# Two graph layers on one core: set-up, projection and the start of the message passes in one block

## The chip, the cores and the metric

The kernel runs on one core of a Trainium2 chip. Five engines work beside each other: TensorE (PE), VectorE (DVE), ScalarE (ACT), GpSimd (POOL) and SyncE (SP, which here only issues transfers). Each runs its own list of instructions in order and waits on semaphores. The metric is the time of one execution in microseconds (us).

## The reference

6250 nodes with 160 features (64 scalars, 32 vectors of three components) and 106250 edges, sorted by destination. Two layers follow each other, each with a residual; what the first one computes before the edges is the projection that this case is about:

```
h   = relu(layernorm(x))                       # per node
sc  = h @ sc_w * a,   t = h @ lin1_w * a       # "own" rows (192) and "table" rows (160), a = node_vec1
w   = silu(edge_scalars @ fc_w1) @ fc_w2       # per edge, 224 weights
mid = products of w, t[src] and edge_attr      # per edge
agg = segment_sum(mid, dst)                    # per node
x1  = x + gate(sc + agg @ lin2_w * a)
```

The second layer sums messages of its own over the same edges and then contracts the sums with each node's features (the update stage).

## The kernel before, in words

Edges are cut into 850 tiles of 125 (TE), five tiles to a group. The kernel is a row of blocks; a block ends when all engines have ended their lists, and only then does the next one begin.

1. `setup_stage` (L185): SP loads the destinations once by tile rows (`rows_i`, 85 partitions) and once transposed (`dst_i`, 125 partitions by 850), the sources (`src_i`, as large) and the edge attributes (`attr`, four times as large). POOL makes index patterns, DVE the identity matrices and zeros. DVE then finds each tile's lowest and highest destination, whether all tiles fit the fast scheme, and the number of passes; POOL reduces the verdict over the partitions (L237). Four small results go to DRAM and come back in other layouts (L215 to L227), `tile_min` as 125 copies; with them DVE places the edges (L279 to L283).
2. `project_stage` (L298): 50 blocks of 125 nodes in 10 chunks of five. SP loads x (three buffers), DVE takes the statistics, ACT normalizes, PE turns and multiplies, DVE scales the result into `rows_out` (two buffers, L393). SP's list for a chunk k (L340 to L350): two or three clears of the sum tables in DRAM, the load of chunk k + 3, then, when DVE has written the chunk, three stores (the table rows and two pieces of the own rows).
3. `fused_start` (L473): SP loads seven weights of the layer, POOL and DVE clear `agg_t`, `cross_in`, `maps` and smaller buffers, DVE packs the tiles' offsets into words (L511 to L525) and scales the weights (L532 to L538).
4. `fused_pass` (L541), in a loop over the number of passes, which is 1 for these edges: a step for every tile, in which POOL issues a gather of table rows (L684) and a scatter-add of the second layer's messages (L696), and PE, DVE and ACT compute the messages, sums and nodes. Its first DVE instruction is L718.
5. `update_stage`: the second layer's contraction.

Of the kernel before, what the change touches and what calls it, by code (L numbers as in the profile page):

```python
# [14 lines left out]
TE = 125  # L15
# [5 lines left out]
G = 5  # L21
# [50 lines left out]
def build(nc, a):  # L72
# [23 lines left out]
    with ExitStack() as top:  # L96
# [29 lines left out]
        with ExitStack() as edges:  # L126
# [16 lines left out]
            setup_stage(nc, a, d, e, sems, ident, ident_b, n_pass, N, T, passes_max)  # L143
            project_stage(nc, a, d, sb, ps, sems, ident, N, e["zeros"], cleared)

            with ExitStack() as layer:
                b = dict(
                    es=sb(layer, "es", [128, HIDA + HIDB]), hid=sb(layer, "hid", [128, HIDA + HIDB]),
                    fc1=sb(layer, "fc1", [128, 128]), fc2=sb(layer, "fc2", [128, 2, W5]),
                    w_s=sb(layer, "w_s", [128, S + V]), w_v=sb(layer, "w_v", [128, V]),  # L150
                    gathered=sb(layer, "gathered", [TE, BT, C]), hot=sb(layer, "hot", [TE, 2, G, 5, WIN]),
                    msg=sb(layer, "msg", [TE, MSGS, MSG]),
                    cross_in=sb(layer, "cross_in", [64, 2, 3, 3, GWIN]),
                    sum_s=sb(layer, "sum_s", [128, 2, GWIN]), sum_v=sb(layer, "sum_v", [128, 2, 3, GWIN]),
# [4 lines left out]
                    earlier=sb(layer, "earlier", [TE, G, TE]), before=sb(layer, "before", [TE, TE]),  # L159
                    spare=sb(layer, "spare", [TE, 1]), double=sb(layer, "double", [TE, G]),  # L160
# [5 lines left out]
                    node_w=sb(layer, "node_w1", [TE, N // TE]), m_s=sb(layer, "m_s", [S, 224]),  # L166
                    m_v=sb(layer, "m_v", [96, 480]), x=sb(layer, "x_mid", [TE, 2, C]), own=sb(layer, "own", [TE, 2, PRE]),
# [5 lines left out]
                    h_t=sb(layer, "h_t1", [96, 2, 2, TE]), maps=sb(layer, "maps", [TE, 2, MAPS * C]),  # L173
# [9 lines left out]


def setup_stage(nc, a, d, e, sems, ident, ident_b, n_pass, N, T, passes_max):  # L185

    q = sems("setup_", "iotas rows loaded chain found worst stored back")
    PG = T // BT
    with ExitStack() as ctx:
        def sb(name, shape, dt=F32):
            return ctx.enter_context(nc.sbuf_tensor(name, shape, dt))

        tile_min, drift_i = sb("tile_min", [TE, T]), sb("drift_i", [PG, 2], I32)
        drift, not_fast = sb("drift", [PG, 2]), sb("not_fast", [128, 1])  # L200
        dst_i, rows_i, rows = sb("dst_i", [TE, T], I32), sb("rows_i", [PG, BT, TE], I32), sb("rows", [PG, BT, TE])
        lo, hi, off, glo = sb("lo", [PG, 2, G]), sb("hi", [PG, 2, G]), sb("off", [PG, 2, G]), sb("glo", [PG, 2])
        misfit, worst, worst_all = sb("misfit", [128, 4 * G + 4]), sb("worst", [128, 1]), sb("worst_all", [128, 1])
        fits, passes_f = sb("fits", [128, 1]), sb("passes_f", [1, 1])
        diagonal, slots_i = sb("diagonal", [128, 128], I32), sb("slots_i", [TE, WIN], I32)
        with nc.Block() as block:
            @block.sync
            def _(sp):
                sp.dma_start(rows_i[:, :, :], a["dst"].rearrange("(p t e) -> p t e", p=PG, t=BT)).then_inc(q["rows"], 16)
                sp.dma_start(dst_i[:, :], a["dst_t"]).then_inc(q["loaded"], 16)  # L210
                sp.dma_start(e["src_i"][:, :], a["src_t"]).then_inc(q["loaded"], 16)
                sp.dma_start(e["attr"][:, :, :], a["attr_t"]).then_inc(q["loaded"], 16)

                sp.wait_ge(q["found"], 1)
                sp.dma_start(d["tile_min"].rearrange("(p t) -> p t", p=PG),  # L215
                             lo[:, :, :].rearrange("p h t -> p (h t)")).then_inc(q["stored"], 16)
                sp.dma_start(d["tile_off"].rearrange("(p t) -> p t", p=PG),
                             off[:, :, :].rearrange("p h t -> p (h t)")).then_inc(q["stored"], 16)
                sp.dma_start(d["group_min"].rearrange("(p h) -> p h", p=PG), glo[:, :]).then_inc(q["stored"], 16)
                sp.dma_start(d["fast"].rearrange("(p o) -> p o", p=1), fits[0:1, :]).then_inc(q["stored"], 16)  # L220
                sp.wait_ge(q["stored"], 64)
                sp.dma_start(tile_min[:, :], d["tile_min"].rearrange("(o t) -> o t", o=1).to_broadcast([TE, T])) \
                    .then_inc(q["back"], 16)
                sp.dma_start(e["tile_off"][:, :], d["tile_off"].rearrange("(o t) -> o t", o=1)).then_inc(q["back"], 16)
                sp.dma_start(e["group_min"][:, :], d["group_min"].rearrange("(o t) -> o t", o=1)) \
                    .then_inc(q["back"], 16)
                sp.dma_start(e["fast"][:, :], d["fast"].rearrange("(o t) -> o t", o=1).to_broadcast([128, 1])) \  # L227
                    .then_inc(q["back"], 16)
                sp.wait_ge(q["back"], 64)

            @block.gpsimd
            def _(pool):
                pool.iota(diagonal[:, :], [[-1, 128]], base=0, channel_multiplier=1).then_inc(q["iotas"], 1)
                pool.iota(slots_i[:, :], [[1, WIN]], base=0, channel_multiplier=0).then_inc(q["iotas"], 1)
                pool.iota(drift_i[:, :], [[1, 2]], base=0, channel_multiplier=2).then_inc(q["iotas"], 1)
                pool.wait_ge(q["worst"], 1)
                pool.partition_all_reduce(worst_all[:, :], worst[:, :], 128, bass.bass_isa.ReduceOp.max) \  # L237
                    .then_inc(q["worst"], 1)

            @block.vector  # L240
            def _(dve):
                chain = Chain(dve, q["chain"])
                dve.memset(e["zeros_b"][:, :], 0.0)
                dve.memset(e["zeros"][:, :], 0.0)
                dve.memset(misfit[:, :], 0.0)
                out_of_tile = misfit[0:PG, 0:2 * G].rearrange("p (h t) -> p h t", h=2)
                out_of_group = misfit[0:PG, 2 * G:4 * G].rearrange("p (h t) -> p h t", h=2)
                dve.wait_ge(q["iotas"], 3)
                dve.tensor_scalar(ident[:, :], diagonal[:, :], 0.0, None, ALU.is_equal)
                dve.tensor_scalar(ident_b[:, :], diagonal[:, :], 0.0, None, ALU.is_equal)  # L250
                dve.tensor_copy(e["slots"][:, :], slots_i[:, :])
                dve.wait_ge(q["rows"], 16)
                chain.step(dve.tensor_copy(rows[:, :, :], rows_i[:, :, :]))
                chain.wait()
                by_group = rows[:, :, :].rearrange("p (h t) e -> p h t e", h=2)
                dve.tensor_reduce(lo[:, :, :], by_group, AX.X, ALU.min)
                chain.step(dve.tensor_reduce(hi[:, :, :], by_group, AX.X, ALU.max))
                chain.wait()
                chain.step(dve.tensor_reduce(glo[:, :], lo[:, :, :], AX.X, ALU.min))
                chain.wait()  # L260
                dve.tensor_tensor(out_of_tile, hi[:, :, :], lo[:, :, :], ALU.subtract)
                dve.scalar_tensor_tensor(drift[:, :], drift_i[:, :], -float(N) / (T // G), glo[:, :], ALU.mult, ALU.add)
                chain.step(dve.tensor_tensor(off[:, :, :], lo[:, :, :], spread(glo[:, :], 2, G), ALU.subtract))
                chain.wait()
                dve.tensor_scalar(misfit[0:PG, 4 * G:4 * G + 2], drift[:, :], float(DRIFT), None, ALU.is_gt)
                dve.tensor_scalar(misfit[0:PG, 4 * G + 2:4 * G + 4], drift[:, :], -float(DRIFT), None, ALU.is_lt)
                dve.tensor_scalar(out_of_tile, out_of_tile, float(WIN - 1), None, ALU.is_gt)
                chain.step(dve.tensor_scalar(out_of_group, off[:, :, :], float(GWIN - WIN), None, ALU.is_gt))
                chain.wait()
                dve.tensor_reduce(worst[:, :], misfit[:, :], AX.X, ALU.max) \  # L270
                    .then_inc(q["worst"], 1)
                dve.wait_ge(q["worst"], 2)
# [9 lines left out]
                chain.wait()  # L282
                chain.step(dve.scalar_tensor_tensor(e["dst_f"][:, :], tile_min[:, :], not_fast[0:TE, :], e["dst_f"][:, :],  # L283
                                                    ALU.mult, ALU.add))
                chain.wait()


def by_component(ap):
# [1246 lines left out]
```

## Time and profile before

| | us |
|---|---|
| time before, median of 3 runs | 4803.62 (4802.13 to 4817.74) |
| the profiled execution | 4817.69 |
| its span, first to last instruction | 4815.8 |
| set-up: SP's first issue to the projection's first load | 0.76 to 37.49 |
| projection, to the start block's first DVE instruction | 37.49 to 210.68 |
| start block, to the pass's first DVE instruction | 210.68 to 229.24 |
| the pass: to POOL's last scatter-add | 229.24 to 3652.1 |

Busy shares over the whole span: PE 76%, POOL 71%, DVE 54%, ACT 23%. They are averages over stages with different limits, so the stages are read one by one: the windows give each engine's busy time in a stretch, the time line gives single instructions with the idle time ahead of them and what ended it, and a wait "<- DMA" names the transfer that came last. DMA share is the mean busy share of the 16 DMA engines. A time on SP's queue (SPq) is the time that the issue took, not the transfer.

### The profile page before, as it was taken

How to read it: one execution, taken by the hardware profiler on the slowest of the kernel's cores; microseconds unless marked ns; L12 is line 12 of the kernel's file. 1: busy time of each engine (PE TensorE's matmuls, PEld its weight loads, DVE VectorE, ACT ScalarE, POOL GpSimd, SP SyncE). 2: the span in 40 equal slices, each digit the busy share in tenths (PEclk: the TensorE clock that was granted, in tenths of full speed). 3: DMA queues.
4: the chain of work that ended last, by engine and by line, in shares of the span. 5: the costliest groups of instructions: out<-in, count | busy, mean ns of one | idle time of the engine just before them, and what ended most of it. 6: DMA issues, size and time to landing. Idle time of an engine off the chain costs nothing. (4 is left out here: it accounts for less than half of the span.)

```text
span 4815.8 us, 68818 instructions
## 1 busy us (share of the span) xinstructions
PE 3647.8 (76%) x17005; PEld 2285.6 (47%) x17174; DVE 2582.1 (54%) x6221; ACT 1106.9 (23%) x3338; POOL 3412.4 (71%) x2043
## 2 busy tenths in 40 slices
PE   4488777777777777777777777777653999999998
PEld 3266555555555555565555555565531222222222
DVE  3345444444444544444444544444422888888887
ACT  2113232233233222232322333233220000000000
POOL 0156888888888888888888888888775545555544
PEclk9988777777787877777777777777756999999999
DMA  3424555555555555555555555555553001011010
GB/s 120 133 61 92 96 94 89 93 94 98 91 95 90 95 92 97 91 91 94 94 95 90 95 90 98 94 94 89 88 83 66 21 22 42 21 30 34 22 33 5
DMA packets 690074, 374.42 MB, mean 78 GB/s; under 512 B 362131, under 2 KB 641414, under 8 KB 689575
## 3 DMA queue, kind: packets, MB, share of 16 engines
q0 software_dynamic: 421600, 138.91, 22.1%
q1 hardware_dynamic: 268100, 231.08, 19.7%
q8 instruction: 166, 2.72, 0.2%
q14 instruction: 208, 1.70, 0.1%
HBM read 238.25 MB, written 128.75 MB: 76 GB/s over the span
## 5 line engine op out<-in xcount | busy, mean ns | idle before, releaser
L696 POOL DMA_INDIRECT sums<-msg_late,idx_now x850 | 1733.6, 2040 | 294.7 <-issue 233.2
L684 POOL DMA_INDIRECT gathered<-table,src_i x850 | 1080.2, 1271 | 321.6 <-issue 214.7
L1055 PEld LDWEIGHTS acc<-hot,msg 125*96 125x96 f32 (+1 forms) x6800 | 931.8, 213 | 561.8 <-issue 549.0
L1055 PE MATMUL acc<-hot,msg 125*96 125x64 f32 (+1 forms) x6800 | 931.8, 293 | 244.5 <-issue 162.6
L749 DVE TENSOR_TENSOR msg<-w_ps,gathered 125x256 f32<-125x256 f32 x425 | 180.2, 424 | 1417.9 <-DMA gathered<-table,src_i 1078.2
L1254 POOL TENSOR_TENSOR half<-terms 125x1024 f32<-125x1024 f32 x150 | 352.0, 2347 | 502.9 <-DVE terms L1419 502.4
L952 ACT ACTIVATE msg_late<-msg_ps 125x160 f32<-125x160 f32 x850 | 255.3, 300 | 1925.8 <-PE msg_ps L1081 1527.4
L1081 PE MATMUL msg_ps<-window,turned_sb 80*125 80x160 f32 x1700 | 532.9, 404 | 87.1 <-ACT turned_sb L958 84.4
L1038 PE MATMUL w_ps<-fc,hid 128*125 128x448 f32 x850 | 557.8, 748 | 0.6 <-ACT hid L936 0.6
L1365 PE MATMUL total<-prod,w_ss 128*64 128x500 f32 (+1 forms) x832 | 425.9, 594 | 33.6 <-DVE prod L1442 28.4
L1074 PE MATMUL turned_ps<-same,hot_late 125*80 125x125 f32 x1700 | 403.3, 327 | 0.0
L1081 PEld LDWEIGHTS msg_ps<-window,turned_sb 80*125 80x125 f32 x1700 | 340.3, 246 | 110.2 <-ACT turned_sb L958 107.3
L753 DVE TENSOR_TENSOR msg<-w_ps,gathered 125x288 f32<-125x288 f32 x850 | 345.2, 448 | 0.0
L1442 DVE TENSOR_TENSOR prod<-rep,a_s 128x500 f32<-128x500 f32 (+1 forms) x416 | 267.6, 654 | 132.5 <-PE rep L1355 129.3
L1365 PE MATMUL total<-prod,w_vv 128*64 128x500 f32 (+1 forms) x624 | 318.2, 592 | 10.1 <-DVE prod L1442 9.7
L1074 PEld LDWEIGHTS turned_ps<-same,hot_late 125*80 125x80 f32 x1700 | 320.8, 193 | 4.6
L1442 DVE TENSOR_TENSOR prod<-rep,a_v 128x500 f32<-128x500 f32 (+1 forms) x312 | 202.2, 655 | 92.3 <-PE rep L1355 91.6
L958 ACT ACTIVATE turned_sb<-turned_ps 80x125 f32<-80x125 f32 x850 | 228.4, 269 | 32.1 <-PE turned_ps L1074 3.9
L1030 PE MATMUL hid_ps<-es,fc 128*128 128x375 f32 (+1 forms) x340 | 167.6, 584 | 88.4 <-DMA es<-in_edge_t 45.7
L1064 PE MATMUL hid_ps<-sum_s,w_s 128*96 128x64 f32 x340 | 72.6, 306 | 208.6 <-DVE sum_s L768 208.6
L1038 PEld LDWEIGHTS w_ps<-fc,hid 128*125 128x125 f32 x850 | 181.9, 253 | 54.4 <-issue 43.9
L1259 POOL TENSOR_TENSOR quarter<-half 125x512 f32<-125x512 f32 x150 | 192.8, 1285 | 11.8
(189 smaller groups left out, 4384.4 us busy)
## 6 DMA issues: line engine op xcount, KB each, us to landing
src_rows<-in_src SPq DMA_DIRECT2D x170, 305.2 KB
window<-maps SPq DMA_DIRECT2D x850, 50.0 KB
maps<-maps SPq DMA_DIRECT2D x50, 390.6 KB
es<-in_edge_t SPq DMA_DIRECT2D x85, 187.5 KB
gathered<-table,src_i POOLq DMA_INDIRECT x850, 3.7
sums<-msg_late,idx_now POOLq DMA_INDIRECT x850
sums<-zeros SPq DMA_DIRECT2D x24, 500.0 KB, 6.0
sums_in<-sums SPq DMA_DIRECT2D x36, 312.5 KB
```

Of the source, the lines that this page charges most:

```text
L684: pool.indirect_dma_start(gathered[:, n % BT, :], None, d["table0"][:, :], bass.IndirectOffsetOnAxis(ap=e["src_i"][:, n:n + 1], axis=0)) \
L696: pool.indirect_dma_start(d["sums1"][t % TABLES][:, :], bass.IndirectOffsetOnAxis(ap=e["idx_now"][:, g % 3, k:k + 1], axis=0), msg_late[:, ...
L753: dve.tensor_tensor(msg[:, to + t, 2 * S:MSG].rearrange("p (i w c) -> p i w c", i=3, w=3), spread(w[0:TE, pair % 2, t, 2 * S:W5].rearrange ...
L952: act.activation(msg_late[:, t % BT, :], msg_ps[0:TE, 0:C], ACT.Copy).then_inc(s["msg_out"], 1)
L958: act.activation(turned[:, t % 2, :], turned_ps[0:rows, 0:TE], ACT.Copy).then_inc(s["turned_out"], 1)
L1038: pe.matmul(w[0:TE, pair % 2, :, 0:W5], hid[:, TE * p:TE * p + TE], b["fc2"][:, :, :], start=True, stop=True).then_inc(s["w_mm"], 1)
L1055: mm = pe.matmul(acc[0:m, c, :, ds(off, WIN)], msg[:, n % MSGS, col:col + m], hot[:, g % 2, k, 1:5, :], start=False, stop=(k == G - 1), sk ...
L1074: pe.matmul(turned_ps[0:rows, 0:TE], hot_late[:, g % 2, k, :, :].rearrange("p n k -> p (n k)"), same[:, g % 2, k, :], start=True, stop=Tru ...
L1081: pe.matmul(msg_ps[0:TE, 0:C], turned[:, t % 2, :], window[:, t % BT, :], start=True, stop=True) \
L1254: pool.tensor_tensor(half[:, :, :], terms[:, i, :, 0, :], terms[:, i, :, 1, :], ALU.add) \
L1365: pe.matmul(total[0:S, 0:n], weight, prod[:, g % 3, 0:n], start=(h == 0), stop=(h == OPS - 1)) \
L1442: dve.tensor_tensor(prod[:, g % 3, 0:n], rep[:, g % 2, 0:n], other, ALU.mult).then_inc(q["prod"], 1)
```

## The change

Blocks 1 to 3 become one, `prepare_stage`. Its frame is the projection, with its order unchanged. SP issues the edge lists and the layer's weights behind the first three loads of x; ahead of chunk 2 it waits for the tile search and stores its four results, ahead of chunk 3 it waits for these stores and reads them back. DVE does the search, the placing of the edges, the packing of offsets, the scaling of weights and the clears between the outputs of single blocks j. POOL now clears `cross_in` and `maps` (DVE did) and both halves of `agg_t` (it did one). The steps `node_rows`, `lowest`, `highest`, `find_misfits`, `judge`, `place_edges`, `pack_offsets` and `layer_weights` hold the same instructions as before; new waits in them are on `rows` (node_rows), `edges` and `back` (place_edges) and `layer` (layer_weights). The buffers that the block fills for the pass are allocated ahead of it, those that only the pass uses behind it. The pass and the update stage are as they were.

```diff
-            setup_stage(nc, a, d, e, sems, ident, ident_b, n_pass, N, T, passes_max)
-            project_stage(nc, a, d, sb, ps, sems, ident, N, e["zeros"], cleared)
             with ExitStack() as layer:
                 b = dict(
...
+                    cross_in=sb(layer, "cross_in", [64, 2, 3, 3, GWIN]),
+                    sum_s=sb(layer, "sum_s", [128, 2, GWIN]), sum_v=sb(layer, "sum_v", [128, 2, 3, GWIN]),
...
+                prepare_stage(nc, a, d, sb, ps, sems, ident, ident_b, e, b, n_pass, cleared, N, T, passes_max)
+                b.update(
                     es=sb(layer, "es", [128, HIDA + HIDB]), hid=sb(layer, "hid", [128, HIDA + HIDB]),
...
-                fused_start(nc, a, d, sems, b, e, N, T)
...
             def _(sp):
...
                 load(1)
                 if K > 2:
                     load(2)
+                sp.dma_start(rows_i[:, :, :], a["dst"].rearrange("(p t e) -> p t e", p=PG, t=BT)).then_inc(q["rows"], 16)
+                sp.dma_start(dst_i[:, :], a["dst_t"]).then_inc(q["edges"], 16)
+                sp.dma_start(e["src_i"][:, :], a["src_t"]).then_inc(q["edges"], 16)
+                sp.dma_start(e["attr"][:, :, :], a["attr_t"]).then_inc(q["edges"], 16)
+                sp.dma_start(b["fc1"][:, :], a["fc1"]).then_inc(q["layer"], 16)
...
+                sp.dma_start(b["m_v"][:, :], a["m_v"]).then_inc(q["layer"], 16)
...
+                sp.wait_ge(q["zeroed"], 1)
                 sp.dma_start(d["maps1"][N:N + WIN, :, :], spread(zeros[0:WIN, 0:C], 1, MAPS)).then_inc(cleared, 16)
                 for k in range(K):
+                    if k == FIND_AT:
+                        sp.wait_ge(q["found"], 1)
+                        sp.dma_start(d["tile_min"].rearrange("(p t) -> p t", p=PG),
+                                     lo[:, :, :].rearrange("p h t -> p (h t)")).then_inc(q["tiles"], 16)
...
+                    if k == BACK_AT:
+                        sp.wait_ge(q["tiles"], 64)
+                        sp.dma_start(tile_min[:, :], d["tile_min"].rearrange("(o t) -> o t", o=1).to_broadcast([TE, T])) \
+                            .then_inc(q["back"], 16)
...
                     for piece in range(8 * TABLES * k // K, 8 * TABLES * (k + 1) // K):
                         clear(piece)
                     if k + 3 < K:
                         sp.wait_ge(q["h"], CB * (k + 1))
                         load(k + 3)
                     sp.wait_ge(q["out"], CB * (k + 1))
...
+            @block.gpsimd
+            def _(pool):
+                pool.iota(diagonal[:, :], [[-1, 128]], base=0, channel_multiplier=1).then_inc(q["iotas"], 1)
...
+                pool.memset(b["cross_in"][:, :, :, :, :], 0.0).then_inc(q["set"], 1)
+                pool.wait_ge(q["set"], 1)
+                pool.memset(b["maps"][:, :, :], 0.0).then_inc(q["set"], 1)
+                pool.wait_ge(q["set"], 2)
+                pool.wait_ge(q["worst"], 1)
+                pool.partition_all_reduce(worst_all[:, :], worst[:, :], 128, bass.bass_isa.ReduceOp.max) \
+                    .then_inc(q["worst"], 1)
+                pool.wait_ge(q["worst"], 2)
+                for k in range(2):
+                    pool.memset(e["agg_t"][:, k, :], 0.0).then_inc(q["set"], 1)
+                    pool.wait_ge(q["set"], 3 + k)
...
             def _(dve):
...
+                dve.memset(zeros[:, :], 0.0).then_inc(q["zeroed"], 1)
+                dve.wait_ge(q["iotas"], 5)
+                dve.tensor_scalar(ident[:, :], diagonal[:, :], 0.0, None, ALU.is_equal).then_inc(q["shaped"], 1)
                 statistics(0)
                 finish(0)
                 statistics(1)
...
                         if blk == 1 and k + 2 < K:
                             statistics(k + 2)
+                        if j == 2:
+                            dve.tensor_scalar(ident_b[:, :], diagonal[:, :], 0.0, None, ALU.is_equal)
+                            dve.tensor_copy(e["slots"][:, :], slots_i[:, :])
+                            dve.memset(e["zeros_b"][:, :], 0.0)
+                            chain.step(dve.memset(misfit[:, :], 0.0))
+                        if j == 3:
+                            node_rows()
+                        if j == 4:
+                            lowest()
+                        if j == 5:
+                            highest()
+                        if j == 7:
+                            find_misfits()
+                        if j == 9:
+                            judge()
+                        if j == late(22):
+                            place_edges()
+                        if j == late(23):
+                            pack_offsets()
+                        if j == late(24):
+                            layer_weights()
+                        if j == late(27):
+                            dve.memset(e["pass_base"][:, :], -float(WIN))
+                            dve.memset(b["sum_s"][:, :, :], 0.0)
+                            dve.memset(b["sum_v"][:, :, :, :], 0.0)
...
                 pe.wait_ge(q["weights"], 49)
+                pe.wait_ge(q["shaped"], 1)
```

## Rows read from the trace of the kernel before

**Rows 1.** Windows of the message passes: us, busy us of each engine, clock, DMA share, GB/s.
```profile
1200.00:2000.00 800.00, 584.10 (x3305) 463.06 (x3344) 384.00 (x1138) 233.55 (x724) 675.38 (x409) 0.76 0.54 93
```

**Rows 2.** POOL's gathers and scatter-adds: count, ns min/median/max, first and last start us.
```profile
L684 POOL DMA_INDIRECT gathered<-table,src_i x850: 1207/1237/2198, 230.1 to 3445.3; - x170
...
L696 POOL DMA_INDIRECT sums<-msg_late,idx_now x850: 1964/1994/2912, 412.4 to 3652.1; - x170
```

**Rows 3.** Time line of the start block: start us, us, instruction, idle before it.
```profile
210.68 0.06 DVE L504 MEMSET pass_base<- 128x1 f32 x1 [22.51 <-PEq L321]
...
218.62 5.35 POOL L498 MEMSET agg_t<- 96x6314 f32 x1
220.69 3.74 DVE L511 TENSOR_SCALAR tile_off_i<-tile_off,fast 1x850 int32<-1x850 f32 x1
224.35 0.28 DVE L512 TENSOR_SCALAR group_min<-group_min,fast 1x170 f32<-1x170 f32 x1
...
227.97 0.29 DVE L538 TENSOR_SCALAR m_v<-m_v 96x288 f32<-96x288 f32 x1
...
229.24 0.15 DVE L718 TENSOR_SCALAR pass_base<-pass_base 128x1 f32<-128x1 f32 x1 [0.97 <-PEq L483]
```

**Rows 4.** Time line from the set-up to the projection's first chunk.
```profile
0.76 0.38 SPq L209 DMA_DIRECT2D rows_i<-in_dst  x1
...
6.99 0.81 DVE L253 CAST rows<-rows_i 85x1250 f32<-85x1250 int32 x1 [4.43 <-DMA rows_i<-in_dst]
...
12.18 0.38 POOL L237 PARTITION_ALL_REDUCE worst_all<-worst  x1 [10.66 <-DVE worst L270]
...
26.34 0.60 DVE L279 CAST dst_f<-dst_i 125x850 f32<-125x850 int32 x1 [13.37 <-DMA attr<-in_attr_t]
...
35.70 0.15 DVE L281 TENSOR_SCALAR not_fast<-fast 128x1 f32<-128x1 f32 x1 [8.76 <-DMA fast<-fast_d]
...
37.49 0.28 SPq L325 DMA_DIRECT2D x_in<-in_x  x1
...
43.61 1.23 DVE L361 BATCH_NORM_STATS2 stats<-x_in 125x6 f32<-125x160 f32 x5 [6.61 <-DMA x_in<-in_x]
```

**Rows 5.** Time line of SP's queue in the projection.
```profile
122.53 4.49 SPq L347 DMA_DIRECT2D table<-rows_out  x1
127.07 3.58 SPq L348 DMA_DIRECT2D own<-rows_out  x1
...
134.58 4.05 SPq L336 DMA_DIRECT2D sums<-zeros  x2
...
154.18 4.17 SPq L347 DMA_DIRECT2D table<-rows_out  x1
```

**Rows 6.** Waits in the projection: us in total, times, longest.
```profile
DVE rows_out L393 <- DMA own<-rows_out: 35.7, 6, 6.7
```

**Rows 7.** Windows of 4 us from set-up, projection and start.
```profile
12.00:16.00 4.00, 0.00 (x0) 0.00 (x0) 0.34 (x3) 0.00 (x0) 0.38 (x1) 1.00 0.32 136
...
52.00:56.00 4.00, 4.00 (x12) 2.46 (x11) 0.83 (x2) 3.40 (x10) 0.00 (x0) 1.00 0.33 111
56.00:60.00 4.00, 4.00 (x12) 2.68 (x12) 2.48 (x13) 0.58 (x2) 0.00 (x0) 1.00 0.14 40
60.00:64.00 4.00, 2.65 (x9) 1.43 (x7) 1.43 (x4) 0.81 (x3) 0.00 (x0) 1.00 0.02 6
...
212.00:216.00 4.00, 0.00 (x0) 0.00 (x0) 2.45 (x3) 0.00 (x0) 0.00 (x0) 1.00 0.58 143
```

**Rows 8.** DMA issues of the first 330 us: KB each.
```profile
attr<-in_attr_t SPq DMA_DIRECT2D x1, 1660.2 KB
...
rows_i<-in_dst SPq DMA_DIRECT2D x1, 415.0 KB
```

**Rows 9.** Windows of the first 120 us of the passes.
```profile
230.00:260.00 30.00, 21.05 (x116) 14.24 (x118) 13.38 (x43) 4.67 (x13) 24.14 (x20) 1.00 0.34 83
...
320.00:350.00 30.00, 25.88 (x126) 19.45 (x127) 13.32 (x48) 6.45 (x17) 12.12 (x10) 0.67 0.20 50
```

More of the change, by code:

```diff
@@ L182, in build @@
         update_stage(nc, a, d, sb, ps, sems, zeros_b, ident, N)
[L185 to L272, printed above, removed]
-                dve.tensor_scalar(fits[:, :], worst_all[:, :], -1.0, 1.0, ALU.mult, ALU.add)
-                chain.step(dve.tensor_scalar(passes_f[:, :], worst_all[0:1, :], float(passes_max - 1 + LATER), 1.0,
-                                             ALU.mult, ALU.add))
-                chain.wait()
-                dve.tensor_copy(n_pass[:, :], passes_f[:, :]).then_inc(q["found"], 1)
-                dve.wait_ge(q["loaded"], 48)
-                chain.step(dve.tensor_copy(e["dst_f"][:, :], dst_i[:, :]))
-                dve.wait_ge(q["back"], 64)
-                chain.step(dve.tensor_scalar(not_fast[:, :], e["fast"][:, :], -1.0, None, ALU.mult))
[L282 to L285, printed above, removed]
@@ L295, in node_blocks, with prepare_stage @@
     return ap.rearrange("(k b p) f -> p k b f", b=CB, p=TE)
-def project_stage(nc, a, d, sb_in, ps_in, sems, ident, N, zeros, cleared):
-    q = sems("proj_", "loaded0 loaded1 loaded2 weights stats aggr var std inv normed h turned h_t mm out stored0 stored1")
-    BLOCKS, K = N // TE, N // (TE * CB)
+def prepare_stage(nc, a, d, sb_in, ps_in, sems, ident, ident_b, e, b, n_pass, cleared, N, T, passes_max):
+    q = sems("prep_", "loaded0 loaded1 loaded2 weights stats aggr var std inv normed h turned h_t mm out stored0 stored1 "
+                      "iotas shaped zeroed set rows edges layer found worst tiles back chain late")
+    BLOCKS, K, PG, NG = N // TE, N // (TE * CB), T // BT, T // G
     ROW = C + PRE
+    zeros = e["zeros"]
     with ExitStack() as ctx:
@@ L310, in project_stage @@
         h_t = sb_in(ctx, "h_t", [96, 3, 2, TE])
[L311 removed]
+        rows_out = sb_in(ctx, "rows_out", [TE, 2, CB, ROW])
         w_s, w_v = sb_in(ctx, "w_s0", [S, S + 96]), sb_in(ctx, "w_v0", [96, 192])
         node_w = sb_in(ctx, "node_w", [TE, N // TE])
+        tile_min, drift_i = sb_in(ctx, "tile_min", [TE, T]), sb_in(ctx, "drift_i", [PG, 2], I32)
+        drift, not_fast = sb_in(ctx, "drift", [PG, 2]), sb_in(ctx, "not_fast", [128, 1])
+        dst_i, rows_i = sb_in(ctx, "dst_i", [TE, T], I32), sb_in(ctx, "rows_i", [PG, BT, TE], I32)
+        rows = sb_in(ctx, "rows", [PG, BT, TE])
+        lo, hi = sb_in(ctx, "lo", [PG, 2, G]), sb_in(ctx, "hi", [PG, 2, G])
+        off, glo = sb_in(ctx, "off", [PG, 2, G]), sb_in(ctx, "glo", [PG, 2])
+        misfit, worst = sb_in(ctx, "misfit", [128, 4 * G + 4]), sb_in(ctx, "worst", [128, 1])
+        worst_all, fits = sb_in(ctx, "worst_all", [128, 1]), sb_in(ctx, "fits", [128, 1])
+        passes_f = sb_in(ctx, "passes_f", [1, 1])
+        diagonal, slots_i = sb_in(ctx, "diagonal", [128, 128], I32), sb_in(ctx, "slots_i", [TE, WIN], I32)
+        order, number = sb_in(ctx, "order", [TE, TE], I32), sb_in(ctx, "number", [TE, 1], I32)
+        tile_off_i = sb_in(ctx, "tile_off_i", [1, T], I32)
+        packed_parts = sb_in(ctx, "packed_parts", [1, 2, NG], I32)
         turned, out = ps_in(ctx, "turned", [128, 4, 512]), ps_in(ctx, "proj", [128, 4, 512])
@@ L377, in finish, with node_rows, lowest, highest @@
                                              ALU.mult, ALU.mult).then_inc(q["normed"], 1)
+                def node_rows():
+                    dve.wait_ge(q["rows"], 16)
+                    chain.step(dve.tensor_copy(rows[:, :, :], rows_i[:, :, :]))
+                def lowest():
+                    chain.wait()
+                    chain.step(dve.tensor_reduce(lo[:, :, :], by_group, AX.X, ALU.min))
+                def highest():
+                    chain.step(dve.tensor_reduce(hi[:, :, :], by_group, AX.X, ALU.max))
@@ new lines, in find_misfits @@
+                def find_misfits():
+                    chain.wait()
+                    chain.step(dve.tensor_reduce(glo[:, :], lo[:, :, :], AX.X, ALU.min))
+                    chain.wait()
+                    dve.tensor_tensor(out_of_tile, hi[:, :, :], lo[:, :, :], ALU.subtract)
+                    dve.scalar_tensor_tensor(drift[:, :], drift_i[:, :], -float(N) / (T // G), glo[:, :], ALU.mult, ALU.add)
+                    chain.step(dve.tensor_tensor(off[:, :, :], lo[:, :, :], spread(glo[:, :], 2, G), ALU.subtract))
+                    chain.wait()
+                    dve.tensor_scalar(misfit[0:PG, 4 * G:4 * G + 2], drift[:, :], float(DRIFT), None, ALU.is_gt)
+                    dve.tensor_scalar(misfit[0:PG, 4 * G + 2:4 * G + 4], drift[:, :], -float(DRIFT), None, ALU.is_lt)
+                    dve.tensor_scalar(out_of_tile, out_of_tile, float(WIN - 1), None, ALU.is_gt)
+                    chain.step(dve.tensor_scalar(out_of_group, off[:, :, :], float(GWIN - WIN), None, ALU.is_gt))
+                    chain.wait()
+                    dve.tensor_reduce(worst[:, :], misfit[:, :], AX.X, ALU.max).then_inc(q["worst"], 1)
@@ new lines, in judge, with place_edges @@
+                def judge():
+                    dve.wait_ge(q["worst"], 2)
+                    dve.tensor_scalar(fits[:, :], worst_all[:, :], -1.0, 1.0, ALU.mult, ALU.add)
+                    chain.step(dve.tensor_scalar(passes_f[:, :], worst_all[0:1, :], float(passes_max - 1 + LATER), 1.0,
+                                                 ALU.mult, ALU.add))
+                    chain.wait()
+                    dve.tensor_copy(n_pass[:, :], passes_f[:, :]).then_inc(q["found"], 1)
+                def place_edges():
+                    dve.wait_ge(q["edges"], 48)
+                    chain.step(dve.tensor_copy(e["dst_f"][:, :], dst_i[:, :]))
+                    dve.wait_ge(q["back"], 64)
+                    chain.step(dve.tensor_scalar(not_fast[:, :], e["fast"][:, :], -1.0, None, ALU.mult))
+                    chain.wait()
+                    chain.step(dve.scalar_tensor_tensor(e["dst_f"][:, :], tile_min[:, :], not_fast[0:TE, :],
+                                                        e["dst_f"][:, :], ALU.mult, ALU.add))
```

185 lines of the change are left out of this document (90 added, 95 removed).

## The prediction

> **What bounds the kernel now.** I read the stages first, by stretches of the whole run. In the message passes (one loop body, 850 tile steps) POOL is the floor: in the stretch from 1200 to 2000 us it is busy 675 of 800 us, and what is left is mostly its own pause between instructions ("issue"); each step is one gather (median 1.24 us) and one scatter-add (1.99 us) [rows 1, 2]. The change touches none of those instructions. So I ask only when the pass may begin: its first instruction is the DVE one of L718 at 229.24 us [rows 3]. Everything ahead of it is in three blocks, and none starts before the one ahead has ended.
>
> The time line of the first block shows a latency chain: SP issues the list of destinations at 0.76, DVE starts on it at 6.99, POOL's reduction is at 12.18, then DVE sits 13.37 us for the edge attributes and 8.76 us for the tile data to come back through DRAM; the projection's first load is issued at 37.49 [rows 4]. The third block, from 210.68 to 229.24, is DVE clearing buffers, a POOL that begins its clear only at 218.62 and ends it at 223.97, a DVE instruction beside it that takes 3.74 us, and small scalings [rows 3].
>
> The projection between them looks as if it had room: the engines are partly idle and the mean DMA share is a third to a half. SP's own time line says otherwise. Its issues follow each other without a pause and each takes about 4 us, which is the time until the queue has room: table, own, own, two or three clears, the next x; a period is (154.18 - 122.53)/2 = 15.8 us per chunk of 625 rows [rows 5]. DVE's wait for its output buffer names the same cause: 35.7 us in six waits for the stores of own [rows 6]. And the share of about 0.33 is a ceiling here: it is 0.32 at 136 GB/s while only edge lists are under way and 0.33 while rows of 640 bytes move [rows 7]. A third of 16 engines carries these transfers, whatever the bytes. So the projection is bound by SP's queue, and a transfer moved into it is paid for unless the queue was empty.
>
> The Trainium skill gives a reason (DMA: Bandwidth & Descriptors, section "Why a DMA increments its semaphore by 16 and not by 1"): a copy from SP is spread over the largest number of engines up to 16 that divides the slowest dimension, the lowest-numbered ones first. For 125 or 85 partitions that is 5 of 16, always the same five, a share of 0.31; the trace agrees with 0.32 and 0.33. This rule speaks against the change: by it the moved lists cannot run beside the projection's stores. By bytes alone they could, which is the first rival.
>
> **The change part by part.**
>
> *Set-up off the path.* SP's load of x, now issued at 37.49, is issued first, at about 0.76 [rows 4]: -36.7 us. Ahead of the first transpose PE now also waits for the identity, which is one DVE clear and one comparison behind POOL's five small iotas, all at the first microseconds; x needs 6.1 us to reach DVE in the trace (37.49 to 43.61) [rows 4], so that wait ends first and costs nothing.
>
> *Start block off the path.* From 210.68 to 229.24 is 18.6 us [rows 3]. One hand-off (from the end of L538 at 228.26 to L718, 1.0 us) stays, and the one into the start block goes (I estimate half of that): -18.1 us.
>
> *What enters the queue.* Behind the third x load SP issues rows_i, dst_i, src_i, attr and the seven layer weights, later four small stores and four reads back. The three lists after rows_i (415, 415 and 1660 KB [rows 8]) take the queue from 6.99 to 26.34, 19.4 us [rows 4]; rows_i, as long as one of the small ones, 415/2490 of that, 3.2. Layer weights: one 4 us window at share 0.58 holds nearly all of them [rows 7]; most come in 128, 96 or 64 rows and use more engines, so between 2 and 4 us, I take 3. The read of tile_min is 415 KB more, 3.2, with its small companions 4. Sum 29.6 us.
>
> *What the queue had free.* Between the first x loads and the first stores the queue runs dry: shares 0.14 and 0.02 in the windows from 56 to 64, behind one of 0.33 [rows 7]. That is 4 x (1 - 0.14/0.33) + 4 x (1 - 0.02/0.33) = 6.1 us, and the edge lists now stand just there. Net addition 23.5 us. Lower bound nothing (all beside other work), upper bound 29.6 plus new gaps (rivals).
>
> *The work moved onto DVE and POOL.* DVE gets the tile search (from 6.99 to just after POOL's reduction at 12.18, some 6 us), placing the edges (0.60 for the first of three instructions) [rows 4], the packing and scalings (about 4 us without L511's stall) and short clears. Of the 172 us its waits for stores alone are 35.7 [rows 6], and in the first two chunks, where PE sets the pace, the queue has 23 us of backlog, so a DVE that is 3 us late delays no store. I cost it at nothing; with that cover gone it is up to 13 us. POOL clears cross_in, maps and both halves of agg_t (5.35 us each [rows 3]); only the end of the block waits for it.
>
> *New waits.* SP stands for "found" ahead of chunk 2; behind it are the tile stores, clears, a load and all later stores. But SP has then just waited for block 9, and "found" comes some 2 us after that block. For the tile stores it waits one chunk later, 16 us after issuing them. DVE's wait for the lists at block 3 comes after their landing (queue position: three x loads and one list, some 18 us; block 3 is not out before 22); at block 22 the reads back are ahead of the x load that block 21 already waits for. All at nothing; the second rival is that they do cost.
>
> *The pass itself.* Same instructions. PE has now the whole start block and more to rest before it, and then a granted clock of 1.00 in its first 30 us against 0.67 later (1.2 and 2.4 GHz mixed) [rows 9]. With a shorter rest it may fall earlier: at worst 21.05 x (1/0.67 - 1) = 10 us, at best 0. I take 0, as PE also ran at 1.00 in the projection, busy 4.00 of 4.00 us in the window from 52 to 56 [rows 7].
>
> **Sum.** -36.7 - 18.1 + 23.5 = -31.3 us: the pass would begin near 198 us. The profiled execution took 4817.69 us (span 4815.8), so 4786.4 by its own clock. It was the upper end of the runs shown, 14.1 us over their median; as the gain lies in the first 230 us, where nothing shows why that run was long, I take it off the median: 4803.6 - 31.3 = 4772.3, say 4772.
>
> **The rivals.**
>
> *All of it is hidden.* The added 29.6 us run on the idle two thirds of the DMA engines, so only the removals count: 4803.6 - 54.8 = 4749. For: by the share most of the DMA engines stand idle. Against: the ceiling of 0.33 in [rows 7] and SP's unbroken issues. With the partly hidden cases 0.13.
>
> *The waits open gaps.* The dry stretch is not filled (+6.1), because SP is held up, and DVE is blocked by POOL's two clears of agg_t (+10.7, as L511 took 3.74 us until POOL's clear ended, where L512, a fifth of its length, took 0.28 [rows 3]) at a moment when a store waits for it: 4772 + 16.8 = 4789. For: L511; SP works strictly in order. Against: the backlog. The Trainium skill (SBUF - State Buffer, section "Who interferes with whom") says that DVE in its two-port modes and GpSimd lock each other out for a whole instruction, which L511's row agrees with. Chance 0.17.
>
> *Slower.* The buffers of the pass are allocated behind those of the preparation, so gathered, hot, msg and the rest get other addresses. If that made each of the 850 steps longer, it decides from 31.3/850 = 37 ns per step on; at 60 ns it is +51 - 31 = +20, 4824 us. For: POOL's steps have no slack. Against: the gathers go to ten buffers at ten addresses, and minimum and median are 1207 and 1237 ns [rows 2]. Chance 0.06, with the case that the searches stay on the path and nothing is won.
>
> **How the numbers follow.** The forecast (4764 to 4780) has 0.64. Range 4752 to 4790: down to most of the hidden case, up to the gaps. 0.3% is 14.4 us, about what this kernel's measurement can tell from no change, so faster means under 4789.2: 0.64 + 0.13 + 0.12 of the gaps' 0.17 = 0.89; the same 0.05 + 0.02 = 0.07; slower 0.04.
>
> **What would show it.** The pass's first DVE instruction at 193 to 204 us instead of 229; SP's issues unbroken from the edge lists to the last store; the first stores some 20 us later after their start than now; DVE's waits for stores longer than 35.7 us in sum; the share flat at 0.3 or above between 10 and 60 us. Wrong would be: the start of the pass near 175 (hidden) or over 212 (gaps), or the time from there to the end changed by over 10 us.

## The result and the profile after

The kernel with one block took 4776.91 us (median of 5 runs, 4768.32 to 4789.98) against 4803.62 us before (5 runs, 4802.13 to 4817.74). The ratio is 0.9935 with a 95% interval of 0.991 to 0.9959: the gain lies between 20 and 43 us; the medians differ by 26.7, the forecast was 31.3. The profiled execution took 4768.32 us, its span is 4766.5 us.

The number that the forecast turned on is the start of the pass. The time line (columns as in [rows 3]) of the kernel after, from SP's first issue to the pass's first instruction:

```profile
0.74 0.37 SPq L250 DMA_DIRECT2D x_in<-in_x  x1
...
7.03 3.51 SPq L259 DMA_DIRECT2D rows_i<-in_dst  x1
...
21.24 10.08 SPq L268 DMA_DIRECT2D m_s<-in_m_s  x1
...
37.89 5.18 SPq L303 DMA_DIRECT2D table<-rows_out  x1
...
47.43 1.23 DVE L343 BATCH_NORM_STATS2 stats<-x_in 125x6 f32<-125x160 f32 x5 [14.27 <-DMA x_in<-in_x]
...
51.42 10.77 POOL L328 MEMSET agg_t<- 96x6314 f32 x2
...
56.55 0.58 DVE L450 TENSOR_SCALAR rows_out<-proj,node_w 125x352 f32<-125x352 f32 x1 [4.22 <-DMA own<-rows_out]
...
107.53 0.64 DVE L405 TENSOR_SCALAR tile_off_i<-tile_off,fast 1x850 int32<-1x850 f32 x1
...
190.14 3.35 SPq L306 DMA_DIRECT2D own<-rows_out  x1
...
200.14 0.15 DVE L733 TENSOR_SCALAR pass_base<-pass_base 128x1 f32<-128x1 f32 x1 [22.80 <-PEq L246]
```

The pass starts at 200.14 instead of 229.24 [rows 3], 29.1 us earlier, inside the 193 to 204 named beforehand. x is issued at 0.74 instead of 37.49 [rows 4]. SP is blocked in its own issues behind the lists (10.08 us in the issue of m_s) and comes to the first stores at 37.89. That is 37.2 us after x was issued; before, it was 25.4 us (62.88 less 37.49):

```profile
62.88 0.27 SPq L347 DMA_DIRECT2D table<-rows_out  x1
```

So the first stores come 11.8 us later after their start, where the prediction named some 20. L405, the instruction that took 3.74 us in the start block [rows 3], takes 0.64.

Windows of the kernel after, in stretches that answer to [rows 7, 9] (us; busy us of PE, weight loads, DVE, ACT, POOL; clock; DMA share; GB/s):

```profile
28.00:32.00 4.00, 3.46 (x9) 2.33 (x10) 1.59 (x2) 4.00 (x13) 0.00 (x0) 1.00 0.32 136
40.00:44.00 4.00, 0.00 (x0) 0.00 (x0) 0.00 (x0) 0.00 (x0) 0.00 (x0) 1.00 0.34 119
...
60.00:64.00 4.00, 4.00 (x12) 2.70 (x12) 1.14 (x5) 0.00 (x0) 2.19 (x1) 1.00 0.36 106
...
200.00:370.00 170.00, 130.87 (x782) 96.93 (x796) 78.08 (x260) 37.49 (x90) 95.02 (x78) 0.84 0.29 72
```

While lists and rows move, the share stays at a third, even from 40 to 44, where every engine is idle: the transfers alone set the pace, and they have no more than that third. It rises where clears of the sum tables move (0.92 from 36 to 40). The dry windows of [rows 7] are gone. DVE's waits for transfers, from the table of waits up to the pass (us in total, times, longest), the two of the kernel after behind the one of the kernel before that [rows 6] does not have:

```profile
DVE stats L361 <- DMA x_in<-in_x: 34.9, 7, 6.7
...
DVE stats L343 <- DMA x_in<-in_x: 53.0, 9, 14.3
...
DVE rows_out L450 <- DMA own<-rows_out: 40.7, 7, 8.3
```

The wait for stores rose from 35.7 to 40.7 us in sum. The wait for x, of which the prediction says nothing, rose more, from 34.9 to 53.0: the loads of x stand behind the lists. The message loop is as before [rows 2]; POOL's two indirect transfers in the kernel after:

```profile
L699 POOL DMA_INDIRECT gathered<-table,src_i x850: 1207/1237/2177, 201.0 to 3404.3; - x170
...
L711 POOL DMA_INDIRECT sums<-msg_late,idx_now x850: 1964/1994/2917, 372.8 to 3605.1; - x170
```

The two profiled executions are 49.4 us apart, more than the start explains. Of that, 29.1 is the start; the way from the pass's start to the first scatter is 172.7 us instead of 183.2 (10.5); the scatters take 3232.3 instead of 3239.7 (7.4); what follows the last scatter 1161.4 instead of 1163.7 (2.3). The last section shows what the 10.5 goes with. So the time from the start of the pass to the end fell by 20.2 us between these two executions, and over 10 was one of the signs named beforehand for being wrong. The medians do not show it: they differ by 2.4 us less than the starts. The profiled execution before lies 14.1 us above its median and the one after 8.6 below its own, the lowest of its runs, so some 23 of the 49.4 us are the choice of these two executions.

### The profile page after: what moved, and what is told of

Same layout as the page of the kernel before. It is cut to its first block and busy times, and to the rows that moved or that the text cites. A ratio compares the mean times of both kernels' runs of the same rounds, so it can differ in the third digit from the quotient of the medians.

```text
span 4766.5 us, 68796 instructions
## 1 busy us (share of the span) xinstructions
PE 3637.2 (76%) x17005; PEld 2280.8 (48%) x17174; DVE 2572.0 (54%) x6218; ACT 1106.8 (23%) x3338; POOL 3419.2 (72%) x2046
## 5 line engine op out<-in xcount | busy, mean ns | idle before, releaser
L1274 POOL TENSOR_TENSOR quarter<-half 125x512 f32<-125x512 f32 x150 | 192.9, 1286 | 11.8
```

What stands on the lines that cost most here:

```text
L1274: pool.tensor_tensor(quarter[:, i, :, :], half[:, :, 0:V // 2], half[:, :, V // 2:V], ALU.add) \
```

## The experiments

In each, the start of the pass is read from one profile. It scatters less than the median, but it scatters: the same set-up, in a block of its own, had x issued behind it at 36.55 to 37.49 us in three profiles, so differences under about 1 us are not read. Each ratio is to the kernel before, measured beside that run. "Theory" is that five of the 16 DMA engines carry the 125-row transfers in the order of SP's list, so that what enters that list is paid for.

**Lists over 16 engines.** The kernel after, with the four lists and tile_min cut into 112 and 13 rows (`rows_i` 80 and 5).

```diff
-                sp.dma_start(e["attr"][:, :, :], a["attr_t"]).then_inc(q["edges"], 16)
+                for p in cut(TE):       # slice(0, 112), slice(112, 125)
+                    sp.dma_start(e["attr"][p, :, :], a["attr_t"][p, :, :]).then_inc(q["edges"], 16)
```

> The changed kernel with each of the four lists, and the read of tile_min, issued as two transfers, of 112 and 13 rows (80 and 5 for rows_i), instead of one of 125 (85). Same bytes, five more issues. Theory (each transfer of 125 rows runs on five of the 16 DMA engines and lists, loads and stores queue behind each other there): the lists take a third of their 22.6 us, tile_min 1 instead of 3.2, so the pass starts some 17 us earlier, at 180 to 187 us instead of 200.1, and the time falls to about 4760. Rival 1 (the lists ran beside the projection for nothing): start unchanged, 198 to 202. Rival 2 (the queue is bound by bytes or by issues, not by the number of engines): unchanged or 1 to 3 us later.

Start 189.03, median 4761.38 us (6 runs), ratio 0.9899 [0.9878, 0.9921]. The lists are paid for, as the theory says, but the start missed its range by 2 us. I had counted on three times the rate. The start, and the windows of this kernel where the lists move:

```profile
189.03 0.15 DVE L744 TENSOR_SCALAR pass_base<-pass_base 128x1 f32<-128x1 f32 x1 [22.81 <-PEq L251]
...
16.00:20.00 4.00, 4.00 (x13) 2.39 (x12) 1.73 (x5) 2.88 (x9) 0.00 (x0) 1.00 1.06 263
20.00:24.00 4.00, 4.00 (x13) 2.73 (x12) 2.89 (x16) 0.21 (x1) 0.00 (x0) 1.00 1.04 215
24.00:28.00 4.00, 1.76 (x6) 0.88 (x5) 2.71 (x5) 0.35 (x2) 0.00 (x0) 1.00 1.01 184
```

All the engines are busy (a share of 1 and above), and move 184 to 263 GB/s in these windows where a third of them moved 136: 1.4 to 1.9 times the rate for three times the engines.

**Everything over 16 engines.** The same cut for the loads of x and the three stores of a chunk.

```diff
-                    sp.dma_start(chunk_of(table_dram, k), rows_out[:, k % 2, :, 96:96 + C]).then_inc(stored[k % 2], 16)
...
+                    for p in cut(TE):
+                        sp.dma_start(chunk_of(table_dram, k)[p, :, :], rows_out[p, k % 2, :, 96:96 + C]) \
+                            .then_inc(stored[k % 2], 16)
...
```

> As e1, and the projection's x loads and its three stores per chunk are cut into 112 and 13 rows as well. Theory: a chunk costs the queue about 7 us instead of 15.8, so SP's queue is no longer the bound and the projection runs at the pace of its engines, 12 to 13 us a chunk as between its first two chunks: the pass starts at 145 to 158 us, the time is about 4725 to 4735. Rival 1 (bytes or issues bound the queue): start at 195 or later. Rival 2 (engines were the bound all along): as e1.

Start 145.76, median 4718.5 us (5 runs), ratio 0.9806 [0.9782, 0.983]: the lowest of all kernels here, its interval clear of that of the kernel after, 58 us under it by the medians, 62 by the ratios. The start is at the lower end of its range, the time below the 4725 to 4735 expected. The start, and DVE's longest waits in this kernel up to the pass:

```profile
145.76 0.15 DVE L747 TENSOR_SCALAR pass_base<-pass_base 128x1 f32<-128x1 f32 x1 [6.46 <-PEq L251]
...
DVE rows_out L464 <- PE proj L541: 71.7, 40, 3.1
DVE pass_base L747 <- PEq L251: 6.5, 1, 6.5
DVE stats L357 <- DMA x_in<-in_x: 2.7, 2, 1.7
```

The waits for stores are gone; DVE waits for PE. SP's first table stores of chunks 6 and 7 (counted from 0) in this kernel:

```profile
104.04 0.31 SPq L316 DMA_DIRECT2D table<-rows_out  x1
...
116.67 0.32 SPq L316 DMA_DIRECT2D table<-rows_out  x1
```

12.63 us per chunk instead of 15.8 [rows 5]; these issues take 0.3 us instead of about 4.

**attr twice.** The kernel after loads attr a second time, into a buffer that nothing reads.

```diff
                 sp.dma_start(e["attr"][:, :, :], a["attr_t"]).then_inc(q["edges"], 16)
+                sp.dma_start(attr_2[:, :, :], a["attr_t"]).then_inc(q["extra"], 16)
```

> The changed kernel with the edge attributes loaded a second time, to a buffer that nothing reads, right behind the first load. Theory (the queue is full from the first load to the last store): the pass starts later by the whole cost of that list, 12 to 13 us, at 212 to 213 us. Rival 1 (lists are hidden in idle time of the queue or on idle DMA engines): later by 0 to 3 us. Rival 2 (it is the number of issues that counts): later by 0.7 us.

Start 213.68, 13.54 us later than after and just above the 212 to 213 expected; median 4794.13 us (10 runs), ratio 0.9968 [0.9953, 0.9983].

```profile
213.68 0.15 DVE L736 TENSOR_SCALAR pass_base<-pass_base 128x1 f32<-128x1 f32 x1 [23.66 <-PEq L247]
```

A transfer put into the list costs its whole duration on five engines; by the working of the prediction 1660.2 KB cost 19.4 x 1660/2490 = 12.93 us. This is what speaks most directly against the rival that hides it.

**All moved loads on ACT's queue.**

```diff
-                sp.dma_start(e["attr"][:, :, :], a["attr_t"]).then_inc(q["edges"], 16)
+                act.dma_start(e["attr"][:, :, :], a["attr_t"]).then_inc(q["edges"], 16)   # and ten more
```

> The changed kernel with the four lists and the seven layer weights issued by ACT, on its own queue, after its first five blocks of features, instead of by SP. Theory (the same five DMA engines serve both queues): they still have the same work, so the pass starts within 5 us of the changed kernel's 200.1. Rival (what is short is SP's queue, in order and full, not the DMA engines): SP is rid of some 25 us of transfers and the pass starts 15 to 25 us earlier, at 175 to 185.

Start 207.46, median 4782.28 us (10 runs), ratio 0.9954 [0.9934, 0.9973]. Outside the expected range and not conclusive: a second thing came in. ACT's own time line in this kernel, and the start:

```profile
11.37 6.66 ACTq L494 DMA_DIRECT2D fc<-in_fc  x1
...
23.63 10.12 ACTq L498 DMA_DIRECT2D m_s<-in_m_s  x1
...
38.24 0.21 ACT L473 ACTIVATE std<-var 125x5 f32<-125x5 f32 x1 [25.36 <-issue]
...
207.46 0.15 DVE L732 TENSOR_SCALAR pass_base<-pass_base 128x1 f32<-128x1 f32 x1 [23.16 <-PEq L246]
```

ACT stood 25 us in its issues, and the projection's normalization stood behind them.

**Only the four lists on ACT's queue.** ACT's four issues then take 0.27 to 0.56 us each, so it is not held up.

> Like the run with lists on ACT's queue, but ACT issues the four lists alone, and the layer weights stay with SP: there ACT had stood some 25 us in its own issues of weights, which mixed two causes. Theory (the five DMA engines are the bound, and both queues end on them): the pass starts at 197 to 205 us, as in the changed kernel (200.1). Rival (SP's queue is the bound): SP is rid of 22.6 us and the pass starts at 175 to 182.

Start 200.23, median 4775.77 us (4 runs), ratio 0.9925 [0.99, 0.995]: as after. A queue of its own buys the lists nothing. SP's time line in this kernel shows why:

```profile
26.07 16.82 SPq L299 DMA_DIRECT2D table<-rows_out  x1
...
200.23 0.15 DVE L733 TENSOR_SCALAR pass_base<-pass_base 128x1 f32<-128x1 f32 x1 [22.62 <-PEq L246]
```

SP began the first store at 26.07 already, and then stood 16.82 us in it, behind the lists that came from ACT. What the lists use up is DMA engines, not places on SP's list.

**The parts apart.** First: the set-up merged, the start block a block of its own as before. The seven weights, POOL's clears and the packing go back to it:

```diff
+                fused_start(nc, a, d, sems, b, e, N, T)
                 passes = nc.values_load(n_pass[0:1, 0:1], min_val=1, max_val=passes_max + LATER)
...
-                sp.dma_start(b["m_v"][:, :], a["m_v"]).then_inc(q["layer"], 16)
...
-                        if j == late(24):
-                            layer_weights()
```

> The changed kernel with the start block as a block of its own again, as before (layer weights, packing, scaling, clears); only the set-up is in the projection. Theory: the 18.1 us come back and the weights' 3 us leave the queue, so the pass starts at 213 to 218 us. Rival (the start block's work had been in the way of the projection, or the start block is bound by a code load that comes anyway): 200 to 208.

Start 215.06, median 4794.84 us (10 runs), ratio 0.9966 [0.9951, 0.9981]. As expected: the start block is worth 14.9 us beside a merged set-up.

```profile
215.06 0.15 DVE L744 TENSOR_SCALAR pass_base<-pass_base 128x1 f32<-128x1 f32 x1 [0.97 <-PEq L509]
```

Second: `setup_stage` kept as it was ahead of the block, and the start block merged into the projection.

```diff
             setup_stage(nc, a, d, e, sems, ident, ident_b, n_pass, N, T, passes_max)
-            project_stage(nc, a, d, sb, ps, sems, ident, N, e["zeros"], cleared)
...
-                fused_start(nc, a, d, sems, b, e, N, T)
```

> The changed kernel with the set-up as a block of its own ahead, as before; only the start block's work is in the projection. Theory: of before's 229.2 the 18.1 us of the start block go, and the weights' 3 us fall into the 6 us in which the queue is dry: 210 to 214 us, so that merging the set-up is worth only 10 to 14 of the 36.7 us that it takes off the path. Rival (merging the set-up saves most of its 36.7 us): the pass starts at 225 or later.

Start 221.51, median 4793.29 us (10 runs), ratio 0.9972 [0.9951, 0.9992]: 7.5 us above the upper end of the expected range. Its time line at the beginning of the projection, the first store and the start:

```profile
37.43 0.28 SPq L344 DMA_DIRECT2D x_in<-in_x  x1
...
49.53 5.50 DVE L456 TENSOR_SCALAR w_s<-w_s 64x160 f32<-64x160 f32 x1
...
49.58 10.77 POOL L392 MEMSET agg_t<- 96x6314 f32 x2
...
54.95 5.50 DVE L457 TENSOR_SCALAR w_v<-w_v 96x192 f32<-96x192 f32 x1
...
73.11 0.28 SPq L374 DMA_DIRECT2D table<-rows_out  x1
...
221.51 0.15 DVE L731 TENSOR_SCALAR pass_base<-pass_base 128x1 f32<-128x1 f32 x1 [22.78 <-PEq L340]
```

In the kernel before, the two scalings take 0.23 and 0.24 us:

```profile
49.73 0.23 DVE L383 TENSOR_SCALAR w_s<-w_s 64x160 f32<-64x160 f32 x1
...
49.88 0.24 DVE L384 TENSOR_SCALAR w_v<-w_v 96x192 f32<-96x192 f32 x1
```

Here each takes as long as one of POOL's two clears, and PE's first transpose waits for w_v until 60.5 instead of 50.2. That is close to the price of the second rival (10.7 us), at a place that I had not looked at: POOL has no tile search to wait for here, and its list, begun at 46.59, reaches the clears just as DVE reaches the scalings. The Trainium skill (SBUF — State Buffer, section "Who interferes with whom") has it that a tensor_scalar in a two-port mode and GpSimd exclude each other for a whole instruction; these rows agree with it.

Third: the same kernel with the clears held until the weights are scaled.

```diff
+                pool.wait_ge(q["weights"], 49)
                 for k in range(2):
                     pool.memset(e["agg_t"][:, k, :], 0.0).then_inc(q["set"], 1)
```

> This is e7_setup_apart with POOL's two clears of agg_t held until DVE has scaled w_s and w_v. In e7's time line the clears run from 49.6 to 60.4 and DVE's two scalings, 0.23 us each in the kernel before, take 5.50 us each from 49.53 on, so that PE's first transpose waits until 60.5 instead of 50.2 and the first store goes out at 73.11 instead of 62.88. Theory (the clears hold DVE's scalings up, and this is what e7 lost beyond its forecast): the scalings are back at 0.25 us or less each, the first store goes out at 62 to 64, and the pass starts at 210 to 213; against the kernel before the median time is lower by about 18 us. Rival (the late first store of e7 has another cause, the longer wait for the weights or the place of the clears does not matter): the scalings stay at several us or PE starts as late for another reason, the pass starts at 219 to 223.

Start 210.39, median 4791.33 us (12 runs), ratio 0.9977 [0.9959, 0.9996]. The time line of this kernel, in which x is issued at 36.55:

```profile
48.57 0.41 DVE L457 TENSOR_SCALAR w_s<-w_s 64x160 f32<-64x160 f32 x1
48.91 0.24 DVE L458 TENSOR_SCALAR w_v<-w_v 96x192 f32<-96x192 f32 x1
...
49.27 10.77 POOL L393 MEMSET agg_t<- 96x6314 f32 x2 [0.39 <-DVE w_v L458]
...
56.91 3.16 DVE L412 TENSOR_SCALAR var<-mv 125x5 f32<-125x5 f32 x1
...
61.94 0.28 SPq L374 DMA_DIRECT2D table<-rows_out  x1
...
210.39 0.15 DVE L732 TENSOR_SCALAR pass_base<-pass_base 128x1 f32<-128x1 f32 x1 [22.87 <-PEq L340]
```

The scalings are short again (0.41 and 0.24 us), the first store goes out 11.2 us earlier than in the kernel above (73.11 there), and the start is 11.1 us earlier. Of both, 0.9 us is the set-up, which was that much shorter in this profile (x issued at 36.55 instead of 37.43); the other 10.2 or so is what the clears' hold on DVE had cost. One short `var` is still held, 3.16 us until the clears end, and ACT's `std` and two scalings of rows wait behind it; yet the first store leaves 25.4 us after x, just as in the kernel before, so the first store is not delayed. The gain over the kernel before was expected at some 18 us; the medians give 7.8, the ratio's interval 2 to 20. The two medians differ by only 2 us, and their intervals overlap: by the time alone these kernels cannot be told apart, so the verdict rests on the time lines.

**The kernel before over 16 engines.** The same cut (lists, tile_min, x, stores) in the kernel before.

> The kernel before, three blocks, with the lists, tile_min, x and the stores of the projection cut into 112 and 13 rows (80 and 5). Theory: set-up some 10 us shorter, projection at the pace of its engines (about 140 us), start block as before: pass at 180 to 192 us, so that merging is worth 35 to 46 us against the same cut in the changed kernel (145.8), more than the 29.1 us that it was worth with the five engines full. Rival (merging is worth what it was, whatever the queue): pass at 172 to 178.

Start 183.53, median 4769.1 us (4 runs), ratio 0.99 [0.9856, 0.9944].

```profile
183.53 0.15 DVE L729 TENSOR_SCALAR pass_base<-pass_base 128x1 f32<-128x1 f32 x1 [0.97 <-PEq L494]
```

Merging is now worth 183.53 - 145.76 = 37.8 us of start instead of 29.1: with the engines spread, less of what is moved is paid for.

## Why the prediction was right, and where its terms were off

- *What bounds the block.* Right, and shown from four sides: taking transfer time away moves the start by 11 and 54 us, adding one moves it by its whole duration, and another queue moves nothing. The rival that hides it (start near 175) falls with attr twice. The Trainium skill (DMA: Bandwidth & Descriptors, section "Why a DMA increments its semaphore by 16 and not by 1") lets 125 rows use 5 engines and 112 rows 16; the share of 0.32 against 1.06 agrees.
- *Set-up off the path (-36.7) and start block off the path (-18.1).* The first is 36.75 in the trace. The start block's block and hand-off are gone as forecast.
- *What enters the queue (+29.6) less the dry stretch (-6.1).* Forecast 23.5 net, measured 36.75 + 18.1 - 29.1 = 25.75: the sum was 2.2 us too small, which is little above the 1 us by which profiles of the same set-up differ. Part of it may be seen: the lists cost 13.54/12.93 of what I took, about 1 us more over 19.4 to 22.6, and the end of the last store's issue is followed by the pass after 6.65 us instead of 6.1 by the start block (0.5). The reads back were put at 4; in the kernel before they move from 30 to 35 us at shares that add up to 4.7 us at 0.31 (an estimate), which would be the rest. No run tried these one by one.
- *The dry stretch.* Parts apart: 229.24 - 215.06 = 14.2 us for the set-up merged, and 229.24 - 210.39 = 18.9 us for the start block merged, of which 0.9 is the shorter set-up of that profile (x issued at 36.55 instead of 37.49), so 17.9; together 32.1 and not 29.1. The 3.0 us between fit the term: alone, the seven weights (3) find the dry stretch still empty and cost nothing; behind the lists they have no gap to go into. No run moved the weights alone, so this is argued.
- *Work moved onto DVE and POOL, new waits (nothing).* Right as a sum: the queue is never empty between 0.74 and 193.5, though DVE waits 14.27 us for an x load that stands behind the lists. The forecast that the first stores come some 20 us later after their start was too much: it was 11.8. In the kernel over 16 engines, where that cover is gone, the same work shows: the two chunks around the placing of the edges and the packing (71.6 to 78 us) take 14.0 us from store to store, the three after them 12.6.
- *The waits open gaps (second rival).* The hold is real: it cost 10.2 us in the kernel with the set-up apart. In the kernel after, POOL reaches its clears only at 51.42, behind the search; DVE's waits beside them are for a store (4.22 us) and for x, and its scaling of rows from PSUM at 56.55 takes 0.58 us beside the clear, no longer than elsewhere. The chance of 0.17 was for a meeting that this order of work avoids, and nothing in the prediction worked that out: in part it is luck. What the clears would cost at another place of this kernel was not tried.
- *The pass (nothing).* The gathers have the same minimum and median, 1207 and 1237 ns, with the buffers at new addresses, so the slower rival is out. But one of the signs of being wrong came up, the 20.2 us from the start of the pass to the end. Of these, 10.5 go with the granted clock; for the 7.4 in the scatters and the 2.3 behind them no cause is shown. PE had rested 27.5 us ahead of the pass instead of 45.7, and its clock was higher (0.84 against 0.80), not lower as the term's bad case had it. By the medians the term of nothing holds: the interval of the gain, 20 to 43 us, has the start's 29.1 in it.
- *The time.* I took the gain off the median and not off the profiled 4817.69. That was the better choice: from there it would have been 4786.4, and 4776.91 came. That the median lies within 5 us of 4772 is partly luck, as the interval of the gain is 23 us wide; the start of the pass, 2.2 us off, is the firmer test.

## What to carry to other kernels

Before filling "idle" time, read what share the transfers of that stretch can reach at all: here a share of 0.33 was the ceiling, and moved loads were paid for at their price on five engines. Transfers of 125 rows cut into 112 and 13 gained more (some 60 us beyond the change, 54 of them seen in the start) than merging the blocks did. And when a clear on POOL is moved, look at which DVE instructions run beside it at its new place, and who waits for them.

## What the runs showed of the hardware that was not expected

*The beginning of the pass goes with the granted clock, and the clock differs from profile to profile.* The clock has two levels, 1.2 and 2.4 GHz (0.5 and 1.00 in the rows); the figures here are means over both. Windows of the first 170 us of the pass in the kernel with everything over 16 engines:

```profile
146.00:316.00 170.00, 140.50 (x715) 102.80 (x716) 66.68 (x225) 33.23 (x82) 87.81 (x72) 0.73 0.24 59
```

and in the kernel with the start block apart:

```profile
215.00:385.00 170.00, 133.56 (x852) 98.53 (x853) 84.05 (x279) 40.92 (x100) 99.01 (x81) 0.89 0.31 74
```

The way from the start to the first scatter is 192.7 us at 0.73 and 165.4 at 0.89. The other profiles lie between, in order: 192.5 at 0.73 (attr twice), 183.2 and 179.9 at 0.80 (before, lists over 16), 174.1 to 171.2 at 0.84 and 0.85 (before over 16, after, the clears late, all on ACT), 170.0 at 0.86 (four lists on ACT, set-up apart). So 10.5 of the 49.4 us between the two profiled executions go with 0.80 against 0.84, a term that I had set at nothing; that the clock is the cause was not tried. What decides the clock is open: attr twice and the kernel after do the same work ahead of the pass but for one load, and have 0.73 and 0.84. PE's rest ahead of the pass does not decide it: it is 45.7 us before (0.80) and 45.6 with the start block apart (0.89), 28.3 with attr twice (0.73) and 27.5 after (0.84). Whether it differs from run to run of one kernel was not tried; the runs of one kernel spread far enough for that (4769.61 to 4804.45 with all loads on ACT).

*Three times the engines gave 1.4 to 1.9 times the rate* for these loads (184 to 263 GB/s against 136), and *an engine that issues transfers can be held in the issue while earlier transfers move*: ACT's own work stood 25.36 us behind its issues of weights, and one issue of SP took 16.82 us behind transfers that ACT had issued. That a full queue is what holds it is my reading; the rows show the held time alone.
